# The FFN weight product in three bf16 passes instead of f32 matmuls

**Profile.** The page is one execution under the profiler, slowest core; times in us unless marked ns, Lnnn a source line. Parts: engine busy times, 40 slices in busy tenths (PEclk is TensorE's granted clock), DMA queues, the critical chain, the costliest instruction groups (busy, mean ns, idle before and its releaser), DMA issues.

```text
span 4964.1 us, 52923 instructions; the slowest of 8 cores (4933.8 to 4964.1 us)
## 1 busy us (share of the span) xinstructions
PE 3844.5 (77%) x14722; PEld 1928.3 (39%) x14722; DVE 1152.4 (23%) x3229; ACT 674.4 (14%) x1479; POOL 386.3 (8%) x726
## 2 busy tenths in 40 slices
PE   4888957875788889867778577857879888677886
PEld 0333424432334455533333233324435555333333
DVE  0110034304310222213232333124202222223213
ACT  0110021012001111101111210021001111111111
POOL 0110002111110000000000011102100000000000
PEclk9999968996899899977778678968989998777877
DMA  5564351224222221221110222241231122211100
GB/s 141 195 211 140 110 162 47 81 93 140 81 77 84 82 74 37 75 79 52 30 52 26 94 95 79 84 146 49 85 117 52 55 79 80 83 35 52 50 24 22
DMA packets 191254, 415.74 MB, mean 84 GB/s; under 512 B 34050, under 2 KB 84482, under 8 KB 190978
## 3 DMA queue, kind: packets, MB, share of 16 engines
q1 hardware_dynamic: 146914, 278.10, 18.5%
q0 software_dynamic: 44064, 134.27, 7.3%
HBM read 278.04 MB, written 134.22 MB: 83 GB/s over the span
## 4 chain that ended last, share of the span: by engine, by line
PE 65%; DMA 17%; DVE 7%; issue 6%; ACT 3%; SPq 1%; DVEq 0%; ACTq 0%; POOLq 0%; POOL 0%
PE pb L400 42%; PE pb L850 9%; PE pb L363 5%; PE pb L682 3%; DMA qT_s<-cB 2%; DMA cA<-wq_hl 2%; DMA cC<-w2t 1%; DMA cA<-wk_hl 1%; PE pb L1022 1%; DMA cB<-x 1%; DMA wk_hl<-cC 1%; DMA wv_hl<-cC 1%; DMA vhb<-v_s 1%; DMA wq_hl<-cC 1%; DMA cA<-wv_hl 1%
## 5 line engine op out<-in xcount | busy, mean ns | idle before, releaser
L400 PE MATMUL pb<-cA 128*128 128x512 bf16 x7104 | 1621.8, 392 | 261.4 <-DMA cC<-ln_s 75.9
L400 PEld LDWEIGHTS pb<-cA 128*128 128x128 bf16 x7104 | 712.6, 101 | 1156.1 <-issue 373.3
L363 PE MATMUL pb<-cC 128*128 128x512 f32 x1024 | 467.7, 611 | 62.2 <-DMA cC<-w2t 41.5
L850 PE MATMUL pb<-vhb,cA 128*128 128x257 f32 x2176 | 480.2, 380 | 8.3 <-DVE sp L866 8.3
L850 PEld LDWEIGHTS pb<-vhb,cA 128*128 128x128 f32 x2176 | 411.7, 189 | 74.5 <-issue 11.3
L400 PE MATMUL pb<-cB,mT 128*128 128x512 bf16 x1536 | 352.3, 394 | 8.8 <-DVE cB L1030 8.8
L832 ACT ACTIVATE cA<-pb 128x512 f32<-128x512 f32 x320 | 191.0, 597 | 998.5 <-PE pb L400 955.2
L363 PEld LDWEIGHTS pb<-cC 128*128 128x128 f32 x1024 | 194.0, 194 | 336.1 <-issue 336.1
L682 PE MATMUL pb<-memz_t,cB 128*128 128x257 f32 x512 | 196.8, 543 | 153.6 <-DVE cB L672 145.3
L400 PE MATMUL pb<-cC 128*128 128x512 bf16 x960 | 241.9, 419 | 2.1 <-DMA vhb<-v_s 2.1
L400 PEld LDWEIGHTS pb<-cB,mT 128*128 128x128 bf16 x1536 | 154.3, 101 | 205.2 <-issue 37.2
(11 more groups left out here) (94 smaller groups left out, 2146.6 us busy)
## 6 DMA issues: line engine op xcount, KB each, us to landing
cC<-w SPq DMA_DIRECT2D x64, 512.0 KB, 4.7
cB<-x SPq DMA_DIRECT2D x64, 512.0 KB, 4.3
cC<-w2t SPq DMA_DIRECT2D x32, 512.0 KB, 3.7
cC<-w2t SPq DMA_DIRECT2D x64, 256.0 KB, 4.4
ln_s<-cB POOLq DMA_DIRECT2D x32, 512.0 KB, 6.0
cA<-wq_hl SPq DMA_DIRECT2D x64, 256.0 KB, 7.0
qT_s<-cB POOLq DMA_DIRECT2D x128, 128.0 KB, 2.1
am_s<-cB POOLq DMA_DIRECT2D x128, 128.0 KB, 2.0
```

What stands on the lines that cost most here:

```text
L363: inst = e.matmul(pb[it][:, 0:512], w1b[:, it * 128:it * 128 + 128], w2b, start=(c == 0), stop=(c == NI - 1))
L400: inst = e.matmul(pq[:, 0:n_free], a, bb, start=(i == 0), stop=(i == n - 1))
L850: inst = e.matmul(pA_[:, 0:HD + 1], expS(i * 512 + jj * 128, i * 512 + jj * 128 + 128), vhb[:, i * (HD + 1):(i + 1) * (HD + 1)], start=(i ...
```

**Timings so far.**

| | before |
|---|---|
| median of the runs | 4962.07 us (4960.91 to 4963.22) |
| time of the profiled execution | 4965.64 us |
| its span, slowest core | 4964.1 us |
| granted TensorE clock, mean of that core | 0.853 |
| TensorE busy | 3844.5 us |
| of that, L363, f32 matmuls of the stage, 1024 passes | 467.7 us |
| VectorE, ScalarE busy | 1152.4, 674.4 us |
| first and last matmul pass of L363 | start at 142.7 and 659.9 us |
| 512 KB load of an attention weight's chunk, issue to landing | 4.3 us (wkt, median) |

**Computes.**

```python
h1 = jnp.einsum('gmh,goh->gmo', xg, W1) + b1[:, None, :]   # W1 [8, 4096, 1024]
h2 = jnp.einsum('gmo,gho->gmh', h1, W2) + b2[:, None, :]   # W2 [8, 1024, 4096]
...
x = x + _L0_attn_ref(_layernorm(x, axis=-1), ...)
x = x + _L0_ffn_ref(_layernorm(x, axis=-1), ...)
```

**Change tried.** The chunk's two f32 buffers are cast to bf16 (high part) by ScalarE, and VectorE subtracts the high part from the f32 value to make the low part. TensorE multiplies high by high, high by low, low by high, 24 bf16 matmuls for a chunk in place of eight f32 ones, into the same banks. The split buffers of W1 take the room of the bias phase's buffers (`w2tc`), which adds two keys to the loads and casts of W1. The split buffers of W2 take the room of the second input buffer `wsin` of the attention weights' splitting, which has one buffer from now on.

```diff
@@ -294,7 +294,7 @@
       reads=["gt"], writes=["gt1m"])
 
     NI = INTER // 128
-    wsin = [cC[:, 5120 + i * 1024:5120 + (i + 1) * 1024] for i in range(2)]
+    wsin = [cC[:, 5120:6144], cC[:, 5120:6144]]
     wsh = cC[:, 7168:7680].bitcast(BF16)
     wsl = cC[:, 7680:8192].bitcast(BF16)
 
@@ -306,7 +306,7 @@
 
     def _emit_wsplit(step):
         wi, c, wt_r, whl = step
-        k = (wi * NCH + c) % 2
+        k = 0
         buf = wsin[k]
         A("sync", lambda e, buf=buf, wt_r=wt_r, c=c: e.dma_start(
             out=buf, in_=wt_r[c]),
@@ -347,24 +347,51 @@
     A("vector", lambda e: e.tensor_tensor(beT[:], beT[:], b2T[:], op=OP.add),
       reads=["beT", "b2T"], writes=["beT"])
 
+    w1hb = [cC[:, 0 + i * 512:512 + i * 512].bitcast(BF16) for i in range(2)]
+    w1lb = [cC[:, 1024 + i * 512:1536 + i * 512].bitcast(BF16)
+            for i in range(2)]
+    w2hb = [cC[:, 6144 + i * 256:6400 + i * 256].bitcast(BF16)
+            for i in range(2)]
+    w2lb = [cC[:, 6656 + i * 256:6912 + i * 256].bitcast(BF16)
+            for i in range(2)]
     for osl in range(2):
         for c in range(NI):
-            w1b = cC[:, 2048 + (c % 2) * 1024:2048 + (c % 2) * 1024 + 1024]
-            w2b = cC[:, 4096 + (c % 2) * 512:4096 + (c % 2) * 512 + 512]
+            s = c % 2
+            w1b = cC[:, 2048 + s * 1024:2048 + s * 1024 + 1024]
+            w2b = cC[:, 4096 + s * 512:4096 + s * 512 + 512]
             A("sync", lambda e, c=c, w1b=w1b: e.dma_start(out=w1b,
                                                           in_=w1_r[c]),
-              writes=[f"w1c{c % 2}"], is_dma=True, tag=f"ld_w1_{osl}_{c}")
+              writes=[f"w1c{s}", "w2tc0" if s == 0 else "w2tc1"],
+              is_dma=True, tag=f"ld_w1_{osl}_{c}")
             A("sync", lambda e, c=c, w2b=w2b, osl=osl: e.dma_start(
                 out=w2b, in_=w2t_r[c][:, osl * 512:osl * 512 + 512]),
-              writes=[f"w2c{c % 2}"], is_dma=True)
-
-            def mmg(e, c=c, w1b=w1b, w2b=w2b):
-                for it in range(8):
-                    inst = e.matmul(pb[it][:, 0:512],
-                                    w1b[:, it * 128:it * 128 + 128], w2b,
-                                    start=(c == 0), stop=(c == NI - 1))
+              writes=[f"w2c{s}"], is_dma=True)
+            A("scalar", lambda e, s=s, w1b=w1b: e.copy(w1hb[s][:], w1b),
+              reads=[f"w1c{s}"], writes=[f"w1h{s}", "w2tc0" if s == 0
+                                         else "w2tc1"])
+            A("vector", lambda e, s=s, w1b=w1b: e.tensor_tensor(
+                w1lb[s][:], w1b, w1hb[s][:], op=OP.subtract),
+              reads=[f"w1c{s}", f"w1h{s}"], writes=[f"w1l{s}"])
+            A("scalar", lambda e, s=s, w2b=w2b: e.copy(w2hb[s][:], w2b),
+              reads=[f"w2c{s}"], writes=[f"w2h{s}"])
+            A("vector", lambda e, s=s, w2b=w2b: e.tensor_tensor(
+                w2lb[s][:], w2b, w2hb[s][:], op=OP.subtract),
+              reads=[f"w2c{s}", f"w2h{s}"], writes=[f"w2l{s}"])
+
+            def mmg(e, c=c, s=s):
+                n = 0
+                for p in range(3):
+                    a_ = w1hb[s] if p < 2 else w1lb[s]
+                    b_ = w2hb[s] if p != 1 else w2lb[s]
+                    for it in range(8):
+                        inst = e.matmul(pb[it][:, 0:512],
+                                        a_[:, it * 128:it * 128 + 128], b_[:],
+                                        start=(c == 0 and p == 0),
+                                        stop=(c == NI - 1 and p == 2))
+                        n += 1
                 return inst
-            A("tensor", mmg, reads=[f"w1c{c % 2}", f"w2c{c % 2}"],
+            A("tensor", mmg,
+              reads=[f"w1h{s}", f"w1l{s}", f"w2h{s}", f"w2l{s}"],
               writes=[f"pb{it}" for it in range(8)], tag=f"mT{osl}.{c}")
             ws = next(_wsteps, None)
             if ws is not None:
```

**Predicted.** The prediction took TensorE to bound the stage's second half and the chain of stores its first. It summed -66 us (second half), +3 (start) and +2 (single buffer) to -61 us, 4901 us, range 4870 to 4940.

**Outcome.** Faster: a run takes 1.1% less time than it did.

The kernel after the change takes 0.9891 of the time before, 95% interval 0.9861 to 0.9920. Of the 4962.07 us of before that is 4908 us, 54 us less. In some executions of either kernel the four cores of one die run at a lower clock; the ratios leave those out.

What follows compares the result with a forecast made beforehand.

Steps and rivals of the forecast that it cites:

- TensorE bounds the second half, and the split into high and low parts hides behind it: Second half: TensorE is the limit; some 3.5 us of split chain a chunk hides behind 5.2 us of matmuls.
- A chunk takes 24 x 217 ns = 5.2 us, so the second half gives 32 x (7.25 - 5.2) = 66 us: Second half: 24 bf16 matmuls bring a chunk from 7.25 to 5.2 us, 66 us less over 32 chunks.
- 3 us for the first split at the start: Start of the weight-product stage: the added casts and subtractions are paid once, 3 us.
- The first half keeps its 8.7 us a chunk: First half: the store chain is untouched, so 8.7 us a chunk is expected again.
- the single input buffer has slack, allow 2 us: First half: subtraction 1.2, load 4.3 and cast 1.05 us are under 8.7 us a chunk; 2 us allowed.
- The strongest case against: First half: lower-clocked TensorE paces at 10.4 us a chunk, 54 us more; late split load adds 16 us: 4971 us.
- Nothing behind the stage changes: After the weight-product stage: the prediction placed the change in the first 660 us and had no term behind it.

**Why the prediction was right, and where it missed.**

The main cause of the gain is the number of passes through TensorE in the second half of the stage. With the bf16 passes in that half alone the stage was 53.1 us shorter, of 56.1 us for the whole change; with a fourth bf16 pass added to the whole change the stage was 1.5 us longer than before (514.7 against 513.2 us). An f32 chunk came every 7.25 us, a chunk of 32 bf16 matmuls every 7.22 us, one of 24 every 5.49 us. A page of the Trainium skill, "FP8 and Floating Point Precision", section "TensorE Precision Notes", says that a true f32 product takes four passes through the array; these periods agree.

- *TensorE bounds the second half, and the split into high and low parts hides behind it.* Right. After the change the casts wait for TensorE there, not the other way round.
- *A chunk takes 24 x 217 ns = 5.2 us, so the second half gives 32 x (7.25 - 5.2) = 66 us.* This term was mis-sized: it measured 54.4 us. The 217 ns held (0.216 us from start to start), though the 178 matmuls that it was read from were 166 of this shape and 12 smaller ones. What failed is the subtraction: the 7.25 us are a whole period with the pause between chunks in it, the 5.2 us are matmuls alone. The pause stays: with f32 it was 7.25 - 32 x 0.216 = 0.34 us a chunk, after the change it is 5.49 - 24 x 0.216 = 0.31 us. 32 x (7.25 - 5.49) = 56 us, and 2 us went at the seam between the halves. What the pause consists of no run shows.
- *3 us for the first split at the start.* Not to be seen: the first matmul starts at 139.6 us in the mean of the cores, at 140.4 before, with several us between cores. It appeared instead at the seam, where the first new split stands behind the eviction of the finished half in the order of ScalarE and VectorE: 10.0 us from the first eviction cast to the next matmul, 8.1 before.
- *The first half keeps its 8.7 us a chunk, plus 2 us for the single input buffer, since a chain of stores, each waiting for the one before, paces it.* The pacing held: from the first store of a low part to the last it took 272.0 us before and 271.9 after, and with stores that don't wait for each other the half fell from 269.9 to 245.8 us. The half was 271.6 us before, so the number nearly held too. The step that failed is "the single input buffer has slack, allow 2 us". With the second input buffer of the attention weights given back, and the bf16 passes kept, the first half took 291.8 us: 20 us more than before, 22 more than with one buffer. So two effects of some 20 us, the split's and the single buffer's, cancelled in the sum, which was luck. 12.8 of the 22 us lie in the chain of stores, where the low part's store took 5.6 to 5.9 us (medians of the cores) with two buffers and 4.8 to 4.9 with one. The order of the transfers suggests why: with the split, a load of W1 waits for W1's subtraction and so comes nearer to that store, and the single buffer moves it away again. This is argued; the two-buffer kernel was profiled once, on another chip than the other experiments that are told here.
- *The strongest case against: TensorE is granted less clock in the first half and paces it.* The clock did fall there, from 0.95 to 0.89 in the mean of the half on the slowest core, and about half of the chunks took some 7.0 us in place of 5.35. It cost nothing that can be seen, because TensorE had 98 us of waits in the stage to absorb it; with a fourth pass, and more work in the same time, the clock was 0.97. With f32 matmuls there was less room. Where they were left in the first half and two cores were granted 0.81, TensorE was busy for 253.5 of 258 us and the half took some 11 us more than on the other six (282.2 and 281.1 against 270.7 in the mean).
- *Nothing behind the stage changes.* In the mean of the cores 5.3 us less, but on the slowest core 11.9 us more (4304.2 to 4316.1 us). No cause was looked for; the cores differ there by 47 us in one execution. It is why the slowest core shows 52 us where the cores' mean shows 62.

The forecast of 4901 us came out near 4908 us with some luck: the second half was over-sized by 11 us, the 5 us that the forecast added for the start and the buffer were not lost there, and behind the stage, where it had no term, the mean of the cores fell by 5 us while the slowest core rose by 12.

**What to carry to other kernels.**

Price a replaced matmul by the passes of the matmul that it replaces, in its own stage, and compare like with like: a period with a period, pauses in both. Here the pause of 0.31 us a chunk stayed, and leaving it out of one side cost the forecast 10 us. Count the gain only over the chunks whose chain runs through TensorE: 97 us less of busy time gave 56 us, all but 2 in the half where no transfer was last. Where a chain of stores paces a loop, look at what the change does to the moment at which loads are issued; here a second buffer cost 19 us of the stage with chained stores and gave 28 us once they were unchained, so test it again after each such step.

**What the runs showed of the hardware.**

Matmuls of 128x128 by 128x512 in bf16 started every 0.216 us at a granted clock of 1.00, though the profile gives each 0.379 us; eight f32 products cost a chunk as much as 32 of them (7.25 and 7.22 us).

Fewer buffers made a loop faster: 269.9 against 291.8 us for 32 chunks, on all eight cores, with equal work and equal bytes. A chip's own part in this is not excluded, as the two-buffer kernel ran on another chip than the experiments with one buffer. A 256 KB store issued from GpSimd took 2.5 us (median) with loads of the sync queue ebbing and 4.8 to 5.9 us right behind a new burst of them, and where the burst fell on the other one of two equal stores, the long time went with it. This suggests that the two queues share what carries them. The Trainium skill, "DMA: Bandwidth & Descriptors", section "Issuing engines are not separate DMA queues", says that transfers started by different engines run on the same 16 DMA engines and interleave; the trace agrees by those 2.5 and 5.9 us.

The core moved 210 GB/s in the first half before, 231 with the stores unchained, and 265 with two input buffers as well: the 210 was a matter of waits.
